# Eight-core LayerNorm, block-masked product and gated low-rank product: new staging, mask, join and ScalarE order

## The diff under test

Staging gets two more slots (in XR2, until unit 3). Masks ahead of stage 2 fall from 10 to 8, come behind tiles 9 to 14 instead of 5 to 14, and GpSimd halves all 8 instead of 3; the mask lead then grows by a new rule to 16 instead of 12, and `blocks` stand where a rule on that lead puts them. Statistics are joined at other places among the `gen` pieces, and the first four tiles are taken in another order. The weights of A are loaded behind tile 6 instead of tile 3, the products with A begin behind tile 8. At the end of stage 1 VectorE mixes units 1 to 4 among the last scores and the softmax; ScalarE does the exponential ahead of h_out(2) and h_out(3), and the first residual loads wait for later units.

```diff
@@ -24,25 +24,25 @@
 NOUT = 4 * NS
 NHALF = NU // 8
 NSTG = 6
+NXS = 2
 NLENT = 16
 NXR2 = 4
 NXR = 9
 RING = 20
 EPS = 1e-5
 ISQ32 = float(1.0 / np.sqrt(32.0))
-FIRST_MASKS = 10
-MASK_LEAD = 12
-
-
-MASKS_BEHIND = [0, 0, 0, 0, 0, 1, 1, 1, 1, 1, 1, 1, 1, 1, 1, 0]
+FIRST_MASKS = 8
+MASK_LEAD = 16
+
+
+MASKS_BEHIND = [0, 0, 0, 0, 0, 0, 0, 0, 0, 1, 1, 2, 2, 1, 1, 0]
 HELD_BACK = {10: 3, 12: 5, 22: 6}
-HALVED = 3
-SUMS_IN = [0, 0, 0, 0, 0, 0, 1, 1, 1, 1, 1, 1, 1, 1, 1, 1]
+SUMS_IN = [0, 0, 0, 0, 0, 0, 0, 0, 0, 0, 1, 1, 2, 2, 1, 1]
 ON_POOL = [2, 3, 2, 3, 3, 3, 3, 3, 3, 3, 3, 2, 3, 3, 3, 2]
 ON_ACT = [2, 2, 2, 2, 2, 2, 2, 2, 2, 1, 2, 2, 2, 2, 2, 1]
-STAIR = [(0, 0, 4), (1, 0, 4), (0, 4, 5), (1, 4, 5), (0, 5, 7), (1, 5, 7), (2, 0, 7), (3, 0, 7), (0, 7, 8), (1, 7, 8), (2, 7, 8), (3, 7, 8)]
-JOINED_BEFORE = {(0, 0): [0], (1, 0): [1], (0, 6): [2], (1, 6): [3], (3, 3): [4], (0, 7): [5], (4, 4): [6], (5, 5): [7], (6, 3): [8], (7, 3): [9], (8, 4): [10], (9, 4): [11], (10, 3): [12], (11, 5): [13], (12, 5): [14], (13, 7): [15]}
-H_PARTS_BEHIND = [0, 0, 0, 1, 2, 1, 0, 1, 1, 1, 0, 1, 0, 0, 0, 0]
+STAIR = [(0, 0, 4), (1, 0, 4), (0, 4, 5), (1, 4, 5), (0, 5, 6), (1, 5, 6), (0, 6, 7), (1, 6, 7), (0, 7, 8), (1, 7, 8), (2, 0, 8), (3, 0, 8)]
+JOINED_BEFORE = {(0, 0): [0], (0, 1): [1], (0, 7): [2], (2, 4): [3], (3, 1): [4], (4, 2): [5], (4, 7): [6], (5, 5): [7], (6, 5): [8], (7, 4): [9], (8, 5): [10], (9, 4): [11], (10, 3): [12], (11, 5): [13], (12, 5): [14], (13, 7): [15]}
+H_PARTS_BEHIND = [0, 0, 0, 0, 0, 0, 0, 0, 2, 2, 1, 1, 1, 1, 0, 0]
 Q_STEP = [5, 6, 7, 8, 9, 9, 10, 11, 12, 13, 14]
 V_STEP = [6, 7, 8, 9, 10, 11, 12, 13, 14, 15]
 
@@ -84,12 +84,16 @@
 
 def lent_tile(slot):
 
-    return NT - 1 - (slot - NSTG) // 2
+    return NT - 1 - (slot - NSTG - NXS) // 2
 
 
 def masks_by(u):
 
-    return min(FIRST_MASKS + 2 * max(u - 3, 0), u + MASK_LEAD, NU) if u >= 0 else FIRST_MASKS
+    if u < 2:
+        return FIRST_MASKS
+    if u <= 6:
+        return FIRST_MASKS + (8 * (u - 1) + 2) // 5
+    return min(16 + (6 * (u - 6) + 4) // 5, u + MASK_LEAD, NU)
 
 
 def masks_at(u):
@@ -101,15 +105,17 @@
 
 
     slot_of, use_of, wait_for = {}, {}, {}
-    last = [(-1 - i, None) for i in range(NSTG + NLENT)][::-1]
-    uses = [0] * (NSTG + NLENT)
+    slots = NSTG + NXS + NLENT
+    last = [(-1 - i, None) for i in range(slots)][::-1]
+    uses = [0] * slots
     count = 0
 
-    def put(piece, sem, value, tile=NT):
+    def put(piece, sem, value, tile):
 
         nonlocal count
-        open_to = [b for b in range(NSTG + NLENT) if b < NSTG or tile < lent_tile(b)
-                   or (piece[0] == "x" and tile == lent_tile(b))]
+        open_to = [b for b in range(slots) if b < NSTG or (b < NSTG + NXS and tile <= NT)
+                   or b >= NSTG + NXS and (tile < lent_tile(b)
+                                           or piece[0] == "x" and tile == lent_tile(b))]
         b = min(open_to, key=lambda i: last[i][0])
         uses[b] += 1
         slot_of[piece], use_of[piece], wait_for[piece] = b, uses[b], last[b][1]
@@ -124,10 +130,11 @@
             put(("m", m), "v_mask", m + 1, ti)
             m += 1
     for u in range(NU):
+        tile = NT if u < 4 else NT + 1
         for m in masks_at(u):
-            put(("m", m), "v_mask", m + 1)
-        put(("w", u), "v_mix", u + 1)
-        put(("W", u), "v_mix", u + 1)
+            put(("m", m), "v_mask", m + 1, tile)
+        put(("w", u), "v_mix", u + 1, tile)
+        put(("W", u), "v_mix", u + 1, tile)
     return slot_of, use_of, wait_for
 
 
@@ -136,20 +143,23 @@
 
 def in_own_tile(r):
     return [s for s in range(4 * r, 4 * r + 4)
-            if SLOT["x", s] >= NSTG and lent_tile(SLOT["x", s]) == r]
+            if SLOT["x", s] >= NSTG + NXS and lent_tile(SLOT["x", s]) == r]
+
+
+def mixed_by(step):
+
+    return min(step + 9 + min(step // 2, 3), NU)
 
 
 def blocks_behind(j):
 
-    if j == 6:
-        return 2
-    h, rest = divmod(j + 12, 8)
-    return h if rest == 0 and 3 <= h < NHALF else None
-
-
-def mixed_by(step):
-
-    return min(step + 9 + min(step // 2, 3), NU)
+    for h in range(2, NHALF):
+        summed = next(u for u in range(NU) if masks_by(u) >= 8 * h + 8)
+        at = next(step for step in range(NU) if mixed_by(step) > summed) + 2
+        assert at <= next(step for step in range(NU) if mixed_by(step) > 8 * h)
+        if at == j:
+            return h
+    return None
 
 
 def build_nc():
@@ -196,7 +206,9 @@
         b = SLOT[piece]
         if b < NSTG:
             return STG.ap()[:, b * 1024:(b + 1) * 1024]
-        at = lent_tile(b) * 2048 + (b - NSTG) % 2 * 1024
+        if b < NSTG + NXS:
+            return XR2.ap()[:, (b - NSTG) * 1024:(b - NSTG + 1) * 1024]
+        at = lent_tile(b) * 2048 + (b - NSTG - NXS) % 2 * 1024
         return XN.ap()[:, at:at + 1024]
 
     def xb_words(half):
@@ -280,7 +292,7 @@
     es = ExitStack()
     S = {}
     for name in (
-        ["c_qm", "c_ld"] + ["st%d" % i for i in range(NSTG + NLENT)]
+        ["c_qm", "c_ld"] + ["st%d" % i for i in range(NSTG + NXS + NLENT)]
         + ["qw%d" % i for i in range(8)] + ["hw%d" % i for i in range(2)]
         + ["xr%d" % i for i in range(NXR)] + ["ot%d" % i for i in range(NXR)]
         + ["bt0", "bt1"]
@@ -370,34 +382,22 @@
 
             qk_load(0)
             g.wait_ge(S["st%d" % SLOT["x", 5]], 16)
-            for i in range(1, 3):
+            squares(0)
+            for i in range(1, 5):
                 qk_load(i)
-            g.wait_ge(S["st%d" % SLOT["x", 3]], 16)
-            for i in range(3, 5):
-                qk_load(i)
-            g.wait_ge(S["st%d" % SLOT["x", 3]], 16)
-            squares(0)
             normalise(0)
             for i in range(5, 8):
                 qk_load(i)
-            for r in range(1, 4):
+            m = 0
+            for r in range(1, NT):
                 squares(r)
+                for _ in range(SUMS_IN[r]):
+                    halve_mask(m)
+                    m += 1
                 normalise(r)
-            for i in range(0, 2):
-                wh_load(i)
-            for r in range(4, 6):
-                squares(r)
-                normalise(r)
-            halve_mask(0)
-            squares(6)
-            normalise(6)
-            halve_mask(1)
-            squares(7)
-            normalise(7)
-            halve_mask(2)
-            for r in range(8, 16):
-                squares(r)
-                normalise(r)
+                if r == 6:
+                    for i in range(0, 2):
+                        wh_load(i)
             g.wait_ge(S["c_ld"], 48)
             g.tensor_tensor(BIAS.ap()[:, 0:NS], BIAS.ap()[:, 0:NS],
                             BIAS.ap()[:, NS:2 * NS], op=ALU.add).then_inc(S["g_bias"], 1)
@@ -460,6 +460,7 @@
             a.activation(sd_t, qm_sb.ap()[:, 0:4], AF.Sqrt, bias=0.0, scale=1.0)\
                 .then_inc(S["a_sq"], 1)
             own_stats(0, range(ON_ACT[0]))
+            own_stats(1, (0,))
             for r in range(NT):
                 a.wait_ge(S["p_m"], r + 1)
                 a.activation(m2s, pairs2(st_ps(r))[:, 0, :], AF.Square).then_inc(S["a_m2"], 1)
@@ -472,8 +473,8 @@
                         scores_q(ti)
                 normalise(r)
                 if r + 1 < NT:
-                    own_stats(r + 1, range(1 if r >= 4 else 0, ON_ACT[r + 1]))
-                if r == 7:
+                    own_stats(r + 1, range(0 if 0 < r < 4 else 1, ON_ACT[r + 1]))
+                if r == 11:
                     h_out(0)
                 if r == 15:
                     h_out(1)
@@ -481,20 +482,18 @@
             def res_load(j):
                 a.dma_start(xres(j), xr_d[j]).then_inc(S["xr%d" % (j % NXR)], 16)
 
-            scores_q(11)
-            scores_q(12)
-            scores_q(13)
-            h_out(2)
-            scores_q(14)
-            scores_q(15)
-            h_out(3)
+            for ti in range(11, NT):
+                scores_q(ti)
             a.wait_ge(S["v_sub"], 1)
             a.activation(ex, sc, AF.Exp, bias=0.0, scale=1.0).then_inc(S["a_exp"], 1)
-            a.wait_ge(S["v_mix"], 4)
+            h_out(2)
+            h_out(3)
+            a.wait_ge(S["v_mix"], 6)
             for j in range(NXR2):
                 res_load(j)
             a.wait_ge(S["p_tr"], 2)
             for j in range(NXR2, NXR):
+                a.wait_ge(S["v_mix"], j + 4)
                 res_load(j)
             for j in range(NOUT):
                 a.wait_ge(S["v_ev"], j + 1)
@@ -560,7 +559,7 @@
 
             def mask_sum(m):
                 x = stage(("m", m)).bitcast(I32).rearrange("p (b r) -> p b r", r=32)
-                if m < HALVED:
+                if m < FIRST_MASKS:
                     v.wait_ge(S["g_half"], 2 * m + 2)
                     x = x[:, :, 0:8]
                 else:
@@ -643,17 +642,17 @@
                     m += 1
                 factors(r)
             scores(10)
+            blocks_on(0)
+            mask_w(0)
             turn(NT - 1)
```

(37 more changed lines are left out.)

## The computation

```python
xn = layernorm(x, axis=-1)                       # x: (8, 2048, 4096)
bm = mask.reshape(Nb, 32, Kb, 32).sum(axis=(1, 3)) > 0
w  = (weight.reshape(Nb, 32, Kb, 32) * bm[:, None, :, None]).reshape(N, K)
attn = einsum('bsk,nk->bsn', xn, w) + bias
result = einsum('bsi,oi->bso', xn, W) + b
q = einsum('bsi,ni->bsn', xn, Wq).reshape(Bt, S, 8, 32)
k = einsum('bsi,ni->bsn', xn, Wk).reshape(Bt, S, 8, 32)
gate = softmax(einsum('bsed,bsed->bse', q, k) / sqrt(32), axis=-1)
h = einsum('bsi,eri->bser', xn, A)               # E = 8, R = 16
combined = einsum('bse,bser,eor->bso', gate, h, Bm)
out = x + attn + result + combined
```

## Where the time went without the edit

| | us |
|---|---|
| median of 3 runs | 1153.6 |
| lowest, highest | 1152.78, 1154.04 |
| the profiled execution's own time | 1154.06 |
| its span on the slowest core | 1152.5 |
| spans of the 8 cores | 1143.4 to 1152.5 |
| busy: PE / DVE / ACT / POOL | 1075.5 / 662.2 / 111.2 / 85.8 |

### One profiled run, no edit

One profiled execution on the slowest core, in us unless ns is written; L12 is line 12 of the kernel. 1 busy time (PEld: TensorE's weight loads), 2 busy tenths in 40 slices (PEclk: granted clock), 3 DMA queues, 4 the chain that ended last, 5 costly groups with the idle time before them and its releaser, 6 DMA issues.

```text
span 1152.5 us, 14591 instructions; the slowest of 8 cores (1143.4 to 1152.5 us)
## 1 busy us (share of the span) xinstructions
PE 1075.5 (93%) x4928; PEld 485.7 (42%) x4928; DVE 662.2 (57%) x781; ACT 111.2 (10%) x196; POOL 85.8 (7%) x105
## 2 busy tenths in 40 slices
PE   0579999976989999999999999999999999999998
PEld 0234444432434444444444444444444444444443
DVE  2466876666766666666656565656565656544211
ACT  3466672100000000000000000000000000000000
POOL 2246542000000000000000000000000000000000
PEclk9879999988999999999999999999999999999999
DMA  8999765599999999999999989899999999965210
GB/s 234 236 297 323 236 205 187 153 337 316 316 320 312 324 320 317 322 317 316 318 315 312 298 294 299 293 292 292 302 291 295 292 302 297 291 225 185 75 43 37
DMA packets 104618, 309.43 MB, mean 268 GB/s; under 512 B 12000, under 2 KB 13152, under 8 KB 104544
## 3 DMA queue, kind: packets, MB, share of 16 engines
q1 hardware_dynamic: 64944, 235.01, 64.1%
q10 hardware_dynamic: 37008, 67.19, 17.9%
q0 software_dynamic: 2592, 6.29, 3.4%
HBM read 281.18 MB, written 33.55 MB: 273 GB/s over the span
## 4 chain that ended last, share of the span: by engine, by line
PE 77%; DMA 12%; DVE 4%; issue 3%; ACT 2%; POOL 1%; SPq 0%; DVEq 0%; ACTq 0%; POOLq 0%
PE PS L765 69%; DMA STG<-mask 6%; PE PS L713 4%; PE PS L779 2%; DMA XN<-xs 2%; PE PS L731 2%; DMA STG<-wf 1%; DMA STG<-xs 1%; DMA WR<-wqk 1%; DVE MS L572 1%; POOL R L354 1%; DVE XN L547 1%; DMA STG<-wa 1%; ACT WH L426 1%; ACT R L440 1%
## 5 line engine op out<-in xcount | busy, mean ns | idle before, releaser
L765 PE MATMUL PS<-XN,WR 128*128 128x512 bf16 x4096 | 911.2, 381 | 5.8 <-DVE WR L604 5.8
L765 PEld LDWEIGHTS PS<-XN,WR 128*128 128x128 bf16 x4096 | 401.9, 98 | 491.9 <-issue 14.9
L604 DVE TENSOR_TENSOR WR<-STG 128x1024 bf16<-128x1024 f32 x128 | 156.9, 1225 | 59.0 <-DMA STG<-wf 48.7
L588 DVE TENSOR_TENSOR STG<-STG,BME 128x1024 f32<-128x1024 f32 x128 | 156.2, 1220 | 43.2 <-DMA STG<-wa 41.8
L572 DVE TENSOR_REDUCE MS<-STG 128x32 bf16<-128x1024 int32 (+1 forms) x122 | 147.1, 1206 | 22.9 <-DMA STG<-mask 22.3
L713 PE MATMUL PS<-WR,XN 128*128 128x512 bf16 x512 | 124.5, 402 | 15.0 <-DVE XN L547 12.9
L621 DVE SCALAR_TENSOR_TENSOR R<-PS,BIAS,R 128x512 f32<-128x512 f32 x70 | 52.4, 749 | 148.5 <-PE PS L779 148.4
L621 DVE SCALAR_TENSOR_TENSOR XR<-PS,BIAS,XR 128x512 f32<-128x512 f32 x58 | 43.4, 749 | 126.1 <-PE PS L779 126.1
L713 PEld LDWEIGHTS PS<-WR,XN 128*128 128x128 bf16 x512 | 52.5, 105 | 80.1 <-issue 29.6
L369 POOL DMA_DIRECT2D R<-BmT x8 | 4.3, 537 | 732.2 <-PE PS L779 703.7
L547 DVE STREAM_TRANSPOSE XN<-R 128x512 f32<-128x512 f32 x64 | 40.6, 684 | 17.9 <-POOL R L354 10.3
(11 more groups left out here) (50 smaller groups left out, 209.6 us busy)
## 6 DMA issues: line engine op xcount, KB each, us to landing
STG<-wa SPq DMA_DIRECT2D x128, 512.0 KB, 6.4
STG<-wf SPq DMA_DIRECT2D x128, 512.0 KB, 7.3
STG<-mask SPq DMA_DIRECT2D x122, 512.0 KB, 8.8
XN<-xs SPq DMA_DIRECT2D x38, 512.0 KB, 15.4
R<-xr ACTq DMA_DIRECT2D x70, 256.0 KB, 7.2
out<-R ACTq DMA_DIRECT2D x70, 256.0 KB, 5.0
XR<-xr ACTq DMA_DIRECT2D x58, 256.0 KB, 6.5
out<-XR ACTq DMA_DIRECT2D x58, 256.0 KB, 4.6
```

The lines of the kernel that those rows point to most:

```text
L588: v.tensor_tensor(w4, w4, bass.AP(blk_on.tensor, blk_on.offset, [list(blk_on.ap[0]), [1, 32], [0, 32]]), op=ALU.mult).then_inc(S["v_mul"], 1)
L604: v.tensor_tensor(WR.ap()[:, (u % RING) * 1024:(u % RING + 1) * 1024], stage(("w", u)), stage(("W", u)), op=ALU.add)\
L765: mm = t.matmul(out_bank(j).rearrange("p (t k) -> p t k", t=4), WR.ap()[:, at:at + 128], xn[:, 4 * g:4 * g + 4, 8 * v + b, :], start=(v == ...
```

## On the chip

About level: a run takes 0.48% less time than it did.

The changed kernel takes 1148.45 us (median; before 1153.26 in the same runs), ratio 0.9952, 95% interval 0.9942 to 0.9963: faster by 0.48%, 5 us or so, where 11.6 were forecast. The profiled execution took 1149.78 us, its slowest core 1148.2. In some executions one die runs slower (1333 us in one of these six); ratios leave them out, and rows come from a core of an undisturbed die.

A forecast was written before the change was run, and what follows sets the result against it. Loads were taken to bound the kernel: x and q and k weights in the first 100 us, masks and weights after stage 1. Sum: 1153.6 - 10 (behind stage 1) - 1.6 (in it) = 1142 us, range 1132 to 1151.

The forecast's parts named there:

- What bounds the stretch: After stage 1 the loads of masks and weights were taken to bound the kernel; from 335 us TensorE runs steadily.
- The lost time and the idle queue: Behind stage 1: some 25 us lost waiting for a mask sum, DMA engines 22 us unused in the 40 us to 220.
- what is left of the loss: Behind stage 1: about 15 of the 25 us stay lost, a gain of 10 us.
- 14 us of queue: Around 193 us: units 1 to 4 mixed among the scores free slots, so some 14 us of DMA work goes sooner.
- 6 us from less residual traffic and one unit fewer ahead of the sum: Ahead of `blocks(3)`: less residual traffic and one unit fewer help by 6 us.
- 14 us of place: Behind stage 1: `blocks(3)` now stands behind block 10, whose end is due 14 us sooner.
- Stage 1: 2 MB less ahead of tiles 4 to 6 gives 1 to 2 us, as products with A no longer fill gaps there.
- The named way to the slow side: Five more halved masks and tile 1's join cost TensorE 12 us in stage 1, gain after under 8: 1158 us; slower 0.09.

## Review

### Why the prediction was wrong in size and right in direction

The prediction said that the kernel would be faster, 1142 us, by 10 us behind stage 1 (the layer normalisation with the q, k and A products) and 1 to 2 us in it. It took 1148.45 (ratio 0.9952): 5.1 us in stage 1 and nothing behind it.

**The main cause.** Behind stage 1 two parts of the change cancel. The earlier mixing of weights lets the load queue go on sooner; but the small TensorE products that spread the mask sums were moved forward, from behind output blocks 6 and 12 to behind 5 and 10. TensorE waits at such a product for a mask sum, although it could go on with its next blocks. With only these products put back, the changed kernel took a ratio of 0.9811 (interval 0.979 to 0.9832), 16 us less, and the time lost behind stage 1 fell from 28.2 to 10.9 us. With only their new places put into the kernel before, it became 15.5 us slower (1.0134), the loss 41.5 instead of 27.4 us. With only the earlier mixing undone (VectorE and ScalarE in their old order at the end of stage 1), the changed kernel became 8.4 us slower.

**What bounds the stretch.** Right for the kernel before: the loads do. The sum of the masks of units 24 to 31 ended at 326.1 us, and at 327.8 us with the products moved forward, 117.7 and 117.8 us behind the end of stage 1: when it lands does not depend on where TensorE waits. In the changed kernel it is right only from 233 us on, as said below.

**The lost time and the idle queue.** Right: the loss was 27.4 us (estimated at 25), and the DMA share in the 40 us around 200 us rose from 0.55 and 0.36 to 0.82 and 1.01.

**The step that failed: what is left of the loss.** The prediction named the new place behind block 10, due 14 us sooner, and still kept 10 us of gain. Its own terms, 14 us of queue and 6 us from less residual traffic and one unit fewer ahead of the sum, against 14 us of place, leave only 6. And the first two together were too large. Counted from the end of stage 1, that mask sum ended at 117.7 us before and at 103.5 us after: 14.2 us sooner, not 20 (15.3 by the medians of the eight cores). The block it holds is due 14.2 us sooner, two blocks of 7.12 us. Nothing is left.

**The term that was mis-sized: the queue.** The earlier mixing is worth 7.3 of those 14.2 us on the core measured (110.8 us with it undone, 103.5 with it) and 9.5 of 15.3 by the medians, not 14. The chain of waits that ends in the sum shows why. In the kernel before and with the mixing undone it runs through the softmax and then loads, on every core. In the changed kernel it runs, on every core, through TensorE's first four blocks and the spreading product behind them, until 232.8 us on the slowest, and VectorE starts the next mask sum only then; the DMA share dipped to 0.86 at 220 to 240 us. In all five kernels with the early mixing the sum landed 100.3 to 101.3 us behind the end of stage 1 (medians), whatever else was changed. The rest of the gain, 5.8 to 6.9 us, fits the 6 us that the prediction gave to less residual traffic and one unit fewer, but no run took these apart.

**The other moved product.** The one behind block 5 instead of 6 was not in the sum, though it waited 10.5 us. It cost nothing by itself here: TensorE had to stand at the next one until 306.8 us in any case. The 28.2 us lost are 25.9 us by which block 11 started late and 2.3 us because it then took 9.24 instead of 6.91 us, with a mean granted clock of 0.70 from 300 to 320 us, so partly at the level of 1.2 GHz. Before, these were 25.7 and 1.7 us. The Trainium skill, "TensorE: Matmul & The Clock Gate", under "Step-by-step: what each phase is for", states that TensorE's products stay in program order and that only weight loads are pulled ahead. The trace agrees: no block's product ran during the 12.1 us wait behind block 10, though with the product two blocks later TensorE ran blocks 11 and 12 before the sum had landed.

**Stage 1.** The gain was forecast at 1 to 2 us, from 2 MB less of A's weights ahead of tiles 4 to 6. It was 5.1 us (end at 203.3 instead of 208.4; 4.8 by the medians), and mostly for another reason. Moving the weights of and products with A alone moved the end by 1.3 us, not at all by the medians, and the time not at all (ratio 1.0008, 0.9998 to 1.0018); with new joins and starting order as well it ended at 207.9 us. With only the masks loaded and summed early again, the changed kernel ended stage 1 at 207.2 us and took 2.4 us longer: keeping them out of the stretch in which the DMA engines are full and GpSimd is on the chain gives 3.9 us on the slowest core and 2.5 by the medians. Without the two extra slots it ended at 202.9 us, so they are not the reason. It needs the rest of the change too: masks kept back in the kernel before, with six slots, late products with A and ten masks, up to two a tile, gained about 3 us up to tile 8 and ended stage 1 at 213.6 us, with loads of x on the chain at 155 to 180 us. Which other part is needed with it stays open.

**The named way to the slow side** did not come: five more halved masks on GpSimd, placed late, cost TensorE no wait in tiles 10 to 15 (0.5 us from 140 to 215 us). Halved early, in tiles 6 to 13, they do lie on the chain. Nor did the new order of the first tiles cost anything: TensorE's waits up to 140 us are 47.7 us, against 50.8 before.

### What to carry to other kernels

Look for small helper products in the program of an engine that does its products in order, where they wait for another engine: each is a barrier for all that stands behind it, so place it as late as its consumer allows, not as soon as its input may be there. When a change both starts a chain of loads sooner and moves the place that waits for it, put landing time and due time into one subtraction; a shift in both may cancel to nothing. Ask also what the chain will hang on once its old start is gone: a queue that may go on sooner can soon wait for the engine that frees its slots. Keep bytes that are not yet needed out of the stretch in which the DMA engines are full.
